# GpSimd's normalisation: a negated mean added instead of the mean subtracted

## The edit

GpSimd computes minus_mean as zero minus the mean of the tile, one value for each of the 128 partitions, in an operation of its own behind var. xn then is (x + minus_mean) * rstd, where it was (x - mean) * rstd. The mean's buffer is free for the next tile when minus_mean is there, where it was when xn was.

```diff
+        zero, minus_mean = sb("zero", [P, 1]), sb("minus_mean", [P, 1])
...
+            def turned_mean(tile):
+
+                if not active(tile):
+                    return
+                after(pool, mv_done[0], tile)
+                after(pool, xn_done, tile - 1)
+                nc.gpsimd.tensor_tensor(minus_mean[:, :], zero[:, :], mv[0][:, 0:1],
+                                        ALU.subtract).then_inc(mean_turned, 1)
+
             def input_normed(tile):
                 if not active(tile):
                     return
                 after_load(pool, x_loaded, tile)
+                after(pool, mean_turned, tile)
                 after(pool, rstd_done[0], tile)
                 after(pool, xn_t_done, tile - 1)
-                nc.gpsimd.tensor_scalar(xn[:, :], x_in[tile % RING][:, :], mv[0][:, 0:1], rstd[0][:, :], ALU.subtract,
+                nc.gpsimd.tensor_scalar(xn[:, :], x_in[tile % RING][:, :], minus_mean[:, :], rstd[0][:, :], ALU.add,
                                         ALU.mult).then_inc(xn_done, 1)
...
+            nc.gpsimd.memset(zero[:, :], 0.0)
...
                 variance(p + 2, 1)
+                turned_mean(p + 2)
                 kept_full(pool, nc.gpsimd, p, 0)
...
                 after(dve, stats_done[n - 1], tile)
-                after(dve, xn_done if n == 1 else y_done, tile - 1)
+                after(dve, mean_turned if n == 1 else y_done, tile - 1)
                 after(dve, var_done[n - 1], tile - 1)
                 nc.vector.bn_aggr(mv[n - 1][:, :], stats[n - 1][:, :]).then_inc(mv_done[n - 1], 1)
```

More of the change, by code:

```diff
@@ L171, in gated_recurrence_ffn @@
             sems(n, 2) for n in ("stats_done", "mv_done", "var_done", "rstd_done"))
+        mean_turned = sem("mean_turned")
         xn_done, xn_t_done, ret_done, wi_done, inp_done, wg_done, gate_done, scaled_gate_done, fresh_done = (
```

## What the kernel has to compute

```python
def _layernorm(x, axis=-1, eps=1e-05):
    m = jnp.mean(x, axis=axis, keepdims=True)
    v = jnp.var(x, axis=axis, keepdims=True)
    return (x - m) / jnp.sqrt(v + eps)

def step(carry, xs):                     # 256 steps, batch 16, width 256
    r, state = carry
    qt, kt, vt = xs                      # qt: the normed x, kt = vt: the context
    r = decay * r + kt * vt
    retained = (qt * r).reshape(B, D)
    inp = retained @ Wi.T + bi
    gate = jax.nn.sigmoid(inp @ Wg.T + bg)
    blended = gate * state + (1.0 - gate) * inp
    state = jnp.tanh(blended @ A.T + inp @ Bm.T)
    out = state @ Wo.T + bo
    return ((r, state), out)

x = x + recurrence(_layernorm(x), ctx, ctx, ...)
x = x + ffn(_layernorm(x), ...)          # w_down(silu(gate) * up), width 256 -> 1024 -> 256
```

## Where the time went without the edit

| | |
|---|---|
| time, median of 3 | 420.98 us |
| the profiled execution | 421.4 us, span 419.5 us |
| TensorE busy (matmul / weight load) | 378.9 us (90%) / 333.9 us (80%) |
| VectorE busy | 340.9 us (81%) |
| ScalarE busy | 260.6 us (62%) |
| GpSimd busy | 223.4 us (53%) |
| chain that ended last | TensorE 78%, VectorE 5%, GpSimd 3%, ScalarE 2% |
| granted TensorE clock, mean | 0.94 |

### Profiler output for the unedited kernel

One profiled execution on the slowest core, in us unless ns is written; L12 is line 12 of the kernel. 1 busy time (PEld: TensorE's weight loads), 2 busy tenths in 40 slices (PEclk: granted clock), 3 DMA queues, 4 the chain that ended last, 5 costly groups with the idle time before them and its releaser, 6 DMA issues.

```text
span 419.5 us, 16403 instructions
## 1 busy us (share of the span) xinstructions
PE 378.9 (90%) x5790; PEld 333.9 (80%) x5880; DVE 340.9 (81%) x1316; ACT 260.6 (62%) x694; POOL 223.4 (53%) x648
## 2 busy tenths in 40 slices
PE   1378999999999999999999999999999999998853
PEld 1377888888889888888888988888888888886421
DVE  4256678888998888888988898898888888888671
ACT  2436556676666666677667666666667766765532
POOL 3155566666555665655566655566656556643200
PEclk9856599999999999999999999999999999999865
DMA  8800112223242334342322232233333422113222
GB/s 265 348 27 2 40 41 63 56 63 75 48 73 65 80 77 78 78 79 77 79 69 63 52 80 63 64 78 77 78 77 79 78 52 42 36 32 41 55 47 63
DMA packets 54033, 30.82 MB, mean 73 GB/s; under 512 B 36416, under 2 KB 52928, under 8 KB 53568
## 3 DMA queue, kind: packets, MB, share of 16 engines
q1 hardware_dynamic: 53376, 28.72, 28.7%
q10 hardware_dynamic: 576, 1.05, 0.8%
HBM read 17.17 MB, written 4.19 MB: 51 GB/s over the span
## 4 chain that ended last, share of the span: by engine, by line
PE 78%; DVE 5%; issue 5%; POOL 3%; ACT 2%; DMA 1%; another core or an unknown queue 1%; POOLq 0%; DVEq 0%; ACTq 0%
PE z_bank L855 28%; PE z_bank L905 14%; PE front L885 7%; PE z_bank L939 7%; PE down_bank L989 6%; PE front L898 6%; PE u_bank L975 4%; PE g_bank L975 3%; PE front L950 2%; ACT state L363 1%; PE g_bank L960 1%; POOL xn L308 1%; POOL kept_lo L230 1%; DMA hq_t<-hq 1%
## 5 line engine op out<-in xcount | busy, mean ns | idle before, releaser
L363 ACT ACTIVATE state<-z_bank 128x32 f32<-128x32 f32 x256 | 50.5, 197 | 109.5 <-PE z_bank L855 105.8
L222 POOL TENSOR_TENSOR kept<-state,scaled_gate 128x32 f32<-128x32 f32 x223 | 57.8, 259 | 109.4 <-ACT state L363 108.2
L855 PEld LDWEIGHTS z_bank<-kept_hi,a_part 128*128 128x128 f16 x2040 | 82.0, 97 | 29.0 <-DVE kept_hi L606 14.2
L855 PE MATMUL z_bank<-kept_hi,a_part 128*128 128x16 f16 x2040 | 90.2, 170 | 5.7 <-DVE kept_hi L606 3.0
L855 PE MATMUL z_bank<-kept_lo,a_part 128*128 128x16 f16 x2040 | 90.8, 171 | 3.1 <-DVE kept_lo L230 1.2
L855 PEld LDWEIGHTS z_bank<-kept_lo,a_part 128*128 128x128 f16 x2040 | 68.8, 96 | 12.0 <-POOL kept_lo L230 1.6
L230 POOL TENSOR_TENSOR kept_lo<-kept,kept_hi 128x32 f16<-128x32 f32 x223 | 57.6, 258 | 38.2 <-DVE kept_hi L606 27.1
L989 PE MATMUL down_bank<-w_q,hq_t 128*128 128x256 bf16 x256 | 59.4, 287 | 6.5 <-DVE x_out L796 3.3
L606 DVE TENSOR_TENSOR kept_hi<-state,scaled_gate 128x32 f16<-128x32 f32 x255 | 48.6, 191 | 20.0 <-ACT state L363 17.6
L438 ACT ACTIVATE silu<-g_bank,gu_step 128x512 f32<-128x512 f32 x64 | 44.0, 687 | 17.0 <-remote 13.3
L739 DVE TENSOR_TENSOR h<-silu,u_bank 128x256 f32<-128x256 f32 x128 | 52.9, 415 | 1.4 <-issue 0.8
(11 more groups left out here) (88 smaller groups left out, 709.1 us busy)
## 6 DMA issues: line engine op xcount, KB each, us to landing
x_in<-x SPq DMA_DIRECT2D x32, 128.0 KB, 2.2
ctx_in<-ctx_t SPq DMA_DIRECT2D x32, 128.0 KB, 2.3
x_res<-x SPq DMA_DIRECT2D x32, 128.0 KB, 2.1
out<-x_out SPq DMA_DIRECT2D x32, 128.0 KB, 1.7
w_f<-w_gate SPq DMA_DIRECT2D x1, 1024.0 KB, 7.3
w_f<-w_up SPq DMA_DIRECT2D x1, 1024.0 KB, 9.3
w_f<-w_down SPq DMA_DIRECT2D x1, 1024.0 KB, 11.4
hq_t<-hq SPq DMA_TRANSPOSE x32, 3.1
```

The source lines that it names most:

```text
L222: ops.tensor_tensor(kept[:, :, :], state_before(eng, tile, s), scaled_gate[tile % 2][:, :, s, :], ALU.mult).then_inc(kept_done[s], 1)
L363: nc.scalar.activation(state[tile % 2][:, :, s, :], z[tile % 2][:, :, s, :], ACT.Tanh, scale=z_scale).then_inc(state_done[s], 1)
L855: last = nc.tensor.matmul(z[tile % 2][:, n, s, :], a_part[part][:, k, n * P:(n + 1) * P], kept_part[:, k, :], start=False, stop=True, skip ...
```

## A guess before measuring

The prediction took TensorE to bound the steady middle, with small drains from late operands. Of about 9.6 us lost at step 4 it counted 8.5 us as gained from 421 us: 412.5 us, range 408.5 to 421.5.

## On the chip

Run time went down by 2.5%.

The changed kernel took 410.17 us (median of 4 runs, 409.75 to 410.9), against 421.06 us (419.08 to 421.25) for the kernel before: a ratio of 0.9754, 95% interval 0.9721 to 0.9786. The span of the profiled execution fell from 419.5 to 408.0 us. The granted TensorE clock is 1.00 (its level of 2.4 GHz) in both kernels from 150 to 350 us, so the clock has no part in what is compared there.

The account below looks back on a forecast made before the run.

Parts of the forecast that it names:

- That the pair decides, and that add is the faster one: GpSimd's xn: add and multiply would run faster than subtract and multiply, near 0.7 us against 1254 ns; chance of faster 0.64.
- the strongest way to the other side: GpSimd's xn: both pairs cost the same, no wait moves, and the time stays at 421 us; chance of same 0.31.
- That the tiny operation costs nothing: GpSimd: the added operation, about 189 ns, stands ahead of a kept that waits 0.6 us on average for ScalarE's state.
- That only 0.5 us of what xn saves can count: VectorE ahead of y: its wait for GpSimd's rstd, 0.5 us in each tile's phase, would go.
- The size: TensorE at step 4: 32 phases of 0.3 us are about 9.6 us, of which 8.5 were counted.
- Where the loss sits: VectorE takes y ahead of step 4's kept_hi, making its products late; TensorE loses about 0.3 us in a phase there.

## Looking back

### Why the prediction was right

The main cause: add and multiply on GpSimd take less than half the time of subtract and multiply (557 ns against 1254 ns for 256 columns), rstd of the second norm, which stands behind xn in GpSimd's list, comes that much earlier, and VectorE no longer loses about 0.5 us in each phase waiting for it ahead of y. The phase fell from 11.36 to 11.00 us, 32 times. Two runs from opposite sides show it: with the slow pair kept but half of xn moved into idle time, so that rstd came earlier, the kernel took 411.64 us; with the fast pair kept but rstd delayed by an operation of 824 ns put behind xn, it took 423.58 us.

**That the pair decides, and that add is the faster one.** Right, but by a lean: the trace had no price for add and multiply, and the prediction took it that subtract and multiply goes a slow path because xn cost more than its width suggests (1254 ns, against 742 ns for an addition of two tiles), and that the other pair would take about 0.7 us. It measured 0.557 us. With subtract put back alone, in the changed kernel's own order and buffers, xn took 1239 ns and the kernel 420.28 us. That both pairs cost the same, the strongest way to the other side, did not come about, but nothing in the trace of before had ruled it out, and the range, up to 421.5 us, took in the time of before. That the pair came out this way was in part luck; what follows from it was worked out.

**That the tiny operation costs nothing.** Right. It takes 192 ns (forecast: about 189) in front of a kept that waits for ScalarE anyway: 0.53 us in most phases before (the forecast went by 0.6 us, the mean of all kepts) and 0.39 us after. The run with subtract put back still has it, at 0.9999 of the time before (0.9979 to 1.0018).

**That only 0.5 us of what xn saves can count.** Right, and it is what kept the forecast from being far too large: xn saves 697 ns in each of 32 tiles, 22 us in all, but the time fell by 10.9 us. VectorE's wait ended after about 0.5 us, and TensorE got 0.36 us out of that in a phase.

**The size.** The prediction read 0.3 us in a phase from the step's products in the chain of waits (0.35 and 0.36 us in place of 0.20 us), 9.6 us in all, and took that down to 8.5 us in case other operands came late. The phase gave 0.36 us, of which step 4's products alone are 0.35 us (0.35, 0.03 between and 0.36 us became 0.39 us), and no new wait took any of it: the deduction was not needed, and 412.5 us was 2.3 us too high.

**Where the loss sits.** Right for the kernel as it stood, since step 4's products had nearly the whole loss, but the reasoning was too narrow. The prediction put the loss to y standing ahead of step 4's kept_hi on VectorE. With y behind that kept_hi, in the kernel before, step 4 was fed in time and the kernel still took 419.58 us: cand and step 5's kept_hi stand behind y as well, and step 5's kept_hi began 1.79 us after the start of the phase's Bm products (inp times Bm, ahead of step 4's products), against 1.84 us before and 1.47 us in the changed kernel. In both orders what counted was the moment at which y could start; the order set only whether TensorE paid at step 4 or at step 5.

### What to carry to other kernels

Where an engine's list is full behind a wait, moving the late operation back a place can merely move the loss (here it won 0.3%); look for what makes its operand late, on the other engine. Work that stands ahead of that operand can be made faster, or be moved into time in which that engine waits anyway: here the first was worth 2.5% and the second 2%, and the gain ended with the wait, not with the time saved. On GpSimd, try another pair of operations for the same formula and read the mean time of the group.

### What the runs showed of the hardware that was not expected

On GpSimd the price of a two-operation instruction with two scalars depends on the operations: 256 columns took 1254 ns with subtract and multiply and 557 ns with add and multiply. Cutting the slow one in two halves did not halve it: 128 columns took 795 ns, so that by an estimate from the two widths a column takes (1254 - 795) / 128 = 3.6 ns, with about 0.34 us whatever the width; by a subtract and multiply of 128 columns put behind the fast xn, which took 824 ns, it is 3.4 ns and 0.39 us. The Trainium skill, GPSIMD Engine Reference, section 3.1, gives 1.8 cycles at 1.2 GHz for each element in the best case; for 256 elements that is an estimate of 384 ns, without what an instruction costs whatever its width. With the 192 ns of the tiny operation, which has one column, put in for that, the estimate is 576 ns: the fast pair is near it, the slow pair isn't. Why subtract is slower no run here shows.

The fast pair can hold up VectorE. In the changed kernel with one more add and multiply put ahead of xn, a kept_hi that ran under xn took 0.43 us in place of 0.19 us and ended at 205.01 us, just behind xn's end at 204.97 us, and with it put behind rstd, a y that began under it took 632 ns on average in place of 407. In the changed kernel itself this did not matter, since kept_hi took 194 ns on average and y 407 from 150 to 350 us: xn runs there while VectorE does other operations. The Trainium skill, SBUF — State Buffer, section "SBUF: two separate sides", says that VectorE and GpSimd share a pair of ports, that an operation of VectorE with two inputs in SBUF contends for it with a GpSimd instruction that reads SBUF, and that the one that starts first keeps it for its whole instruction. The kept_hi under the fast pair agrees. Under the slow pair the hold-up is there too, but it ends earlier. With the subtract and multiply of 128 columns put behind the fast xn, kept_hi of step 3 began 0.16 us into it, took 0.32 us and ended 0.32 us before it did. In the kernel before, kept_hi of step 3 began 0.70 us into xn, ran wholly inside it and took its usual 0.19 us. The two timelines:

```profile
206.56 0.80 POOL L327 TENSOR_SCALAR spare<-ones,minus_half,eps 128x128 f32<-128x128 f32 x1
...
206.72 0.32 DVE L627 TENSOR_TENSOR kept_hi<-state,scaled_gate 128x32 f16<-128x32 f32 x1
```

```profile
205.04 1.22 POOL L308 TENSOR_SCALAR xn<-x_in,mv,rstd 128x256 f32<-128x256 f32 x1
...
205.74 0.19 DVE L606 TENSOR_TENSOR kept_hi<-state,scaled_gate 128x32 f16<-128x32 f32 x1
```

So the slow pair does not hold up VectorE for its whole length, and no run here shows what it does in the rest of it.
